# Routing weights of later expert pairs spread by DMA instead of TensorE

## The edit

For pairs from p = 9, 5, 3 and 6 on in turns 0 to 3, no `wbc_mm` is issued. Instead, per turn, TensorE transposes the weights in FP32, ACT copies them to SBUF, four DMAs write them to DRAM as 32 rows, and for each such pair two DMAs read a row each and broadcast it over 64 partitions of an SBUF tile. There are 12 tiles, 8 of them in the buffer of V and 4 of their own. VectorE multiplies two SBUF operands. Such pairs are weighed one step after their product instead of two. Of the first expert layer, the last down step comes at k = 36 instead of 38, and the first values and scores of attention move with it. Up products go on in two banks (`THIRD_FROM` is 17, `in_bank` is false). The casts of the attention weights are in six halves instead of five pieces, four of the low parts on GpSimd.

```diff
+SPREAD_FROM = (9, 5, 3, 6)
+THIRD_FROM = (17, 17, 17, 17)
-VALUES_AT = (30, 32, 35, 37)
-SCORES_AT = {35: 0, 36: 1, 38: 2}
+VALUES_AT = (30, 32, 34, 36)
+SCORES_AT = {34: 0, 35: 1, 36: 2}
+LOW_ON_DVE = (27, 29, 31, 33, 65, 66, 67)
+PIECES_ON_POOL = (2, 3, 4, 5)
+PIECES_LOW_AT = (9, 10, 11, 13, 14, 15)
+PIECES_AT = ((1, 8), (1, 9), (1, 11), (1, 12), (1, 13), (1, 14))
-W_CASTS = ((0, 0), (1, 0), (0, 1), (1, 1), (2, None))
+W_CASTS = ((0, 0), (1, 0), (2, 0), (0, 1), (1, 1), (2, 1))
...
+def spread(j):
+    turn, p = divmod(j, STEPS)
+    return p >= SPREAD_FROM[turn]
...
 def hidden_step(j):
-    at = min(j + LAG, TURNS * STEPS - 1 - left // 2)
+    lag = 1 if spread(j) or (p == 0 and turn > 0) else LAG
+    at = min(j + lag, TURNS * STEPS - 1 - left // 2)
...
 def down_step(j):
-    return hidden_step(j) + DOWN_LAG - runs_down
+    early = hidden_step(j) <= j + 1
+    at = max(hidden_step(j) + DOWN_LAG - (runs_down or early), split_step(j) + 1)
+    return at if j == WHOLE_DOWNS else max(at, down_step(j - 1))
...
+                def rows_to_dram(g):
+                    sp.wait_ge(rows_up, g + 1)
+                    for j in range(SUB):
+                        sp.dma_start(w_rows_dram[g * E:(g + 1) * E, j * P:(j + 1) * P],
+                                     left[j * E:(j + 1) * E, :]).then_inc(rows_out, 16)
+                    sp.wait_ge(rows_out, 16 * SUB * (g + 1))
...
+                def spread_weights(g, first, last):
+                    for p in range(max(first, SPREAD_FROM[g]), last + 1):
+                        k = g * STEPS + p
+                        before = tile_user_before(k)
+                        if before is not None:
+                            sp.wait_ge(hidden_up, routed(before))
+                        if g >= SEQS and tile_of(k) < V_TILES:
+                            sp.wait_ge(av_ps, 2 * HEAD_PAIRS)
+                        for e in range(2):
+                            row = g * E + 2 * (p - 1) + e
+                            sp.dma_start(w_tile(k)[e * I:(e + 1) * I, :],
+                                         w_rows_dram[row:row + 1, :].broadcast_to([I, T])).then_inc(w_tile_in[tile_of(k)], 16)
...
+                rows_to_dram(0)
+                spread_weights(0, 1, PAIRS)
                 sp.wait_ge(chunk_hi, len(CHUNKS))
...
                 sp.wait_ge(down_done, WHOLE_DOWNS)
                 for i in range(len(W_PIECES)):
                     sp.dma_start(staged_piece(i), dram["w_attn"][:, (i + 1) * WP:(i + 2) * WP]).then_inc(w_in[i], 16)
+                    if i == 0:
+                        rows_to_dram(1)
+                        spread_weights(1, 1, 8)
+                    if i == 1:
+                        spread_weights(1, 9, 11)
+                spread_weights(1, 12, PAIRS)
...
+                rows_to_dram(2)
+                spread_weights(2, 1, PAIRS)
+                rows_to_dram(3)
+                spread_weights(3, 1, PAIRS)
...
+                    nc.tensor.transpose(w_rows_ps(r), w_norm[:], ident[:])
...
-                    weighted = [j for j in at_step(hidden_step, k, layer) if j % STEPS > 0]
+                    weighted = [j for j in at_step(hidden_step, k, layer) if j % STEPS > 0 and not spread(j)]
...
                 def take_w_t(r):
                     act.wait_ge(w_t_in_ps, r + 1)
+                    copy(left[:], w_rows_ps(r)).then_inc(rows_up, 1)
...
                 def weigh(j):
                     dve.wait_ge(up_used, j + 1)
-                    dve.wait_ge(wbc_up, routed(j))
                     h = hidden_at(j)
-                    nc.vector.tensor_mul(h[:], h[:], wbc_bank(j)[:]).then_inc(hidden_up, 1)
+                    if spread(j):
+                        dve.wait_ge(w_tile_in[tile_of(j)], 32 * uses_of_tile(j))
+                        unweighted = up_bank(j) if in_bank(j) else h
+                        nc.vector.tensor_mul(product(j)[:], unweighted[:], w_tile(j)).then_inc(hidden_up, 1)
+                    else:
+                        dve.wait_ge(wbc_up, by_matmul(j))
+                        nc.vector.tensor_mul(h[:], h[:], wbc_bank(j)[:]).then_inc(hidden_up, 1)
```

More of the change, by code:

```diff
@@ L104, with by_matmul, tile_of, uses_of_tile @@
 EARLY_HIDDEN = 8
+SPREAD_FROM = (9, 5, 3, 6)
+V_TILES = 2 * KB
+OWN_TILES = 4
+W_TILES = V_TILES + OWN_TILES
+V_FIRST = (0, 2, 4, 6, 1, 3, 5, 7, 8, 9, 10, 11)
+OWN_FIRST = (8, 9, 10, 11, 0, 1, 2, 3, 4, 5, 6, 7)
+TILE_ORDER = (V_FIRST, V_FIRST, OWN_FIRST, OWN_FIRST)
+TILE_AT = ((1, 2), (3, 4))
+THIRD_FROM = (17, 17, 17, 17)
 W_T_AT = ((0, FIRST_WEIGHTED[0] - 1), (1, LAG), (3, 3))
 START_AT = (28, 30, 32, 34)
-VALUES_AT = (30, 32, 35, 37)
-SCORES_AT = {35: 0, 36: 1, 38: 2}
+VALUES_AT = (30, 32, 34, 36)
[4 more added lines that the diff above has]
+PIECES_AT = ((1, 8), (1, 9), (1, 11), (1, 12), (1, 13), (1, 14))
 GATES_AHEAD = (SEQS * STEPS, SEQS * STEPS + 1)
 W_PIECES = ("q", "k", "v")
-W_CASTS = ((0, 0), (1, 0), (0, 1), (1, 1), (2, None))
+W_CASTS = ((0, 0), (1, 0), (2, 0), (0, 1), (1, 1), (2, 1))
 def steps_under(cols):
     return -(-cols // W_STEP)
+def spread(j):
+    turn, p = divmod(j, STEPS)
+    return p >= SPREAD_FROM[turn]
+def by_matmul(k):
+    return sum(j % STEPS > 0 and not spread(j) for j in range(k + 1))
+def tile_of(j):
+    turn, p = divmod(j, STEPS)
+    return TILE_ORDER[turn][(p - SPREAD_FROM[turn]) % W_TILES]
+def uses_of_tile(j):
+    return sum(spread(i) and tile_of(i) == tile_of(j) for i in range(j + 1))
+def tile_user_before(j):
+    return max((i for i in range(j) if spread(i) and tile_of(i) == tile_of(j)), default=None)
 def hidden_step(j):
@@ L126, in hidden_step, with in_bank @@
     left = TURNS * STEPS - 1 - j
-    at = min(j + LAG, TURNS * STEPS - 1 - left // 2)
+    lag = 1 if spread(j) or (p == 0 and turn > 0) else LAG
+    at = min(j + lag, TURNS * STEPS - 1 - left // 2)
     return max(at, turn * STEPS + FIRST_WEIGHTED[turn] + (p - 1) // CATCH_UP) if turn in FIRST_WEIGHTED else at
+def in_bank(j):
+    return False
 def down_step(j):
@@ L150, in split_step @@
 def split_step(j):
-    return hidden_step(j) + 1 if j >= WHOLE_DOWNS else None
+    if j < WHOLE_DOWNS:
+        return None
+    at = hidden_step(j) + (hidden_step(j) > j + 1)
+    return at if j == WHOLE_DOWNS else max(at, split_step(j - 1))
 def splits(j):
@@ L163, in low_on_dve @@
 def low_on_dve(j):
-    return (SEQS * STEPS - 8 < j < SEQS * STEPS and j % 2 == 1) or j >= TURNS * STEPS - 3
+    return j in LOW_ON_DVE
 def bf16_bits(a):
@@ L255, in program, with w_tile @@
         v = sb("v", [P, KB, HEADS, D])
+        own_tiles = sb("own_tiles", [P, OWN_TILES, T])
+        def w_tile(j):
+            t = tile_of(j)
+            if t < V_TILES:
+                return v[:, t // 2, t % 2 * HP:(t % 2 + 1) * HP, :].rearrange("p h d -> p (h d)")
+            return own_tiles[:, t - V_TILES, :]
         stage = sb("stage", [P, HP * T + 2 * P_COLS])
@@ L270, in cast_from @@
             kind, half = W_CASTS[c]
-            if half is None:
-                return staged_piece(kind)
+            if kind == 2:
+                return staged_piece(kind)[:, half * HALF_PIECE:(half + 1) * HALF_PIECE]
             return staged_piece(kind)[:, half * HALF_PIECE:(half + 1) * HALF_PIECE].rearrange("p (a c) -> p a c", c=P)
@@ L276, in cast_to @@
             kind, half = W_CASTS[c]
-            if half is None:
-                return w_values(part)
+            if kind == 2:
+                return w_values(part)[:, half * HALF_PIECE:(half + 1) * HALF_PIECE]
             pairs = w[:, half * HP // 2 * PER_PAIR:(half + 1) * HP // 2 * PER_PAIR]
@@ L313, in up_bank, with product, up_user_before @@
                 return (up_ps[0], up_ps[1], wbc_ps, out_ps)[k % UP_BANKS]
-            return up_ps[k % 2]
+            g, p = divmod(k, STEPS)
+            return (up_ps + [wbc_ps])[k % 3] if p >= THIRD_FROM[g] else up_ps[k % 2]
+        def product(k):
+            return up_bank(k) if in_bank(k) and low_on_dve(k) else hidden_at(k)
+        def up_user_before(k):
+            return max(j for j in range(k) if up_bank(j) is up_bank(k))
         def wbc_bank(k):
@@ L348, in w_t_ps, with w_rows_ps @@
             return (qk_ps if r == 2 else misc_ps)[0:SPLIT * E, :].bitcast(BF16)
+        def w_rows_ps(r):
+            return (qk_ps if r == 2 else misc_ps)[:, 2 * P:3 * P]
         def x_tile(s):
@@ L353, in program @@
         w_saved_dram = nc.dram_tensor("w_split_scratch", [P, LENT], F32, kind="Internal").ap()
+        w_rows_dram = nc.dram_tensor("w_rows_scratch", [TURNS * E, T], F32, kind="Internal").ap()
         inv_dram = nc.dram_tensor("inv_scratch", [4 * KB, P], F32, kind="Internal").ap()
@@ L376, in program @@
         up_used, hidden_up, hi_up, lo_up = sem("up_used"), sem("hidden_up"), sem("hi_up"), sem("lo_up")
+        rows_up, rows_out = sem("rows_up"), sem("rows_out")
+        w_tile_in = [sem(f"w_tile_in{i}") for i in range(W_TILES)]
         down_done, tile_done = sem("down_done"), sem("tile_done")
@@ L527, in center_mm @@
```

(81 more changed lines are left out.)

1 line of the change is left out of this document (added).

## The program it belongs to

```python
x = x + 0.5 * ffn(layernorm(x))
x = x + attn(layernorm(x))          # 16 heads of 64, rotary, causal
x = x + 0.5 * ffn(layernorm(x))

def ffn(h):                         # 32 experts of width 64, 8 chosen per token
    topk_idx, topk_w = gate(h)      # sigmoid, 2 of 4 groups, top 8, normalized, * 2.5
    outs = einsum(silu(h @ wg[e]) * (h @ wu[e]), wd[e])   # for every expert e
    return sum over chosen e of topk_w * outs + shared_mlp(h)
```

## The kernel as it stood

| | |
|---|---|
| time, median of 3 (lowest to highest) | 382.32 us (381.19 to 382.72) |
| profiled execution: own time | 380.97 us |
| its span on the slowest core | 379.2 us |
| TensorE matmul busy | 356.4 us (94%) |
| VectorE busy | 263.2 us (69%) |
| ACT busy | 205.6 us (54%) |
| GpSimd busy | 167.0 us (44%) |
| DMA moved | 19.19 MB |

### One profiled run, no edit

One profiled execution on the slowest core, in us unless ns is written; L12 is line 12 of the kernel. 1 busy time (PEld: TensorE's weight loads), 2 busy tenths in 40 slices (PEclk: granted clock), 3 DMA queues, 4 the chain that ended last, 5 costly groups with the idle time before them and its releaser, 6 DMA issues.

```text
span 379.2 us, 6513 instructions; the slowest of 8 cores (375.7 to 379.2 us)
## 1 busy us (share of the span) xinstructions
PE 356.4 (94%) x2129; PEld 220.4 (58%) x2129; DVE 263.2 (69%) x786; ACT 205.6 (54%) x515; POOL 167.0 (44%) x135
## 2 busy tenths in 40 slices
PE   5998999999979899999999999999789999999996
PEld 3564555677655555545554555644445677776763
DVE  0595589648766877857887877879863456877465
ACT  3381222456545776647775786646792454445443
POOL 0307600455763445564555255453600456546651
PEclk9999999999998999999999999999989999999999
DMA  7930380400000111000111221311210000000000
GB/s 180 293 119 2 157 230 2 144 23 0 2 1 0 31 29 30 30 30 1 30 57 57 56 57 57 82 32 58 91 50 29 0 1 1 2 1 28 3 0 28
DMA packets 8577, 19.19 MB, mean 51 GB/s; under 512 B 1792, under 2 KB 2688, under 8 KB 8160
## 3 DMA queue, kind: packets, MB, share of 16 engines
q1 hardware_dynamic: 7824, 18.58, 16.6%
q10 hardware_dynamic: 720, 0.20, 0.2%
HBM read 15.04 MB, written 3.74 MB: 50 GB/s over the span
## 4 chain that ended last, share of the span: by engine, by line
PE 53%; DVE 10%; ACT 7%; issue 3%; POOL 2%; DVEq 0%; POOLq 0%
PE misc_ps L815 8%; PE weights_or_transposed L793 4%; PE up_or_scores L767 4%; ACT stage L1049 4%; PE misc_ps L828 4%; PE gate_or_scores L767 3%; PE out_or_transposed L514 2%; PE out_or_transposed L516 2%; PE out_or_transposed L515 2%; PE up_or_scores L514 2%; PE weights_or_transposed L654 2%; PE qk_ps L514 2%; PE up_or_scores L516 2%; PE up_or_scores L515 2%; PE gate_or_scores L514 2%
## 5 line engine op out<-in xcount | busy, mean ns | idle before, releaser
L1138 POOL TENSOR_TENSOR hidden_lo<-hidden,hidden_hi 128x512 fp32r<-128x512 f32 x44 | 57.2, 1300 | 89.1 <-ACT hidden_hi L997 87.0
L991 ACT ACTIVATE hidden<-gate_or_scores 128x512 f32<-128x512 f32 x60 | 35.9, 598 | 77.7 <-PE gate_or_scores L516 69.2
L1439 DVE TENSOR_TENSOR hidden<-hidden,up_or_scores 128x512 f32<-128x512 f32 x60 | 41.0, 685 | 38.4 <-PE up_or_scores L516 31.4
L1203 POOL TENSOR_TENSOR swapped<-swapped,rot_k 128x512 f32<-128x512 f32 x16 | 20.4, 1278 | 49.6 <-DVE swapped L1486 49.6
L1059 ACT COPY e_cols<-weights_or_transposed 128x512 f32<-128x512 f32 (+1 forms) x48 | 25.0, 521 | 27.7 <-PE out_or_transposed L793 27.7
L1418 DVE TENSOR_TENSOR hidden<-hidden,weights_or_transposed 128x512 f32<-128x512 f32 x53 | 36.1, 682 | 5.5 <-PE weights_or_transposed L654 5.5
L815 PE MATMUL misc_ps<-e_cols,v 128*64 128x512 f32 (+3 forms) x256 | 39.1, 448 | 0.0
L1497 DVE CUSTOM_DVE_ANT_0 up_or_scores<-up_or_scores,causal 128x256 f32<-128x256 f32 (+2 forms) x64 | 30.2, 524 | 7.1 <-PE up_or_scores L767 7.0
L1497 DVE CUSTOM_DVE_ANT_0 gate_or_scores<-gate_or_scores,causal 128x256 f32<-128x256 f32 (+2 forms) x64 | 30.2, 524 | 7.0 <-PE gate_or_scores L767 7.0
L997 ACT CAST hidden_hi<-hidden 128x512 fp32r<-128x512 f32 x51 | 31.1, 614 | 4.9 <-DVE hidden L1418 2.8
L1203 POOL TENSOR_TENSOR swapped<-swapped,rot_q 128x512 f32<-128x512 f32 x16 | 20.4, 1275 | 29.6 <-DVE swapped L1486 25.4
(11 more groups left out here) (226 smaller groups left out, 871.2 us busy)
## 6 DMA issues: line engine op xcount, KB each, us to landing
inv_bc<-inv_scratch SPq DMA_DIRECT2D x32, 128.0 KB, 3.0
w_split_scratch<-w SPq DMA_DIRECT2D x3, 1024.0 KB, 7.8
w<-w_split_scratch SPq DMA_DIRECT2D x12, 256.0 KB, 3.3
stage<-in_w_ffn SPq DMA_DIRECT2D x2, 768.0 KB, 13.8
stage<-in_w_attn SPq DMA_DIRECT2D x3, 512.0 KB, 7.0
stage<-in_w_ffn SPq DMA_DIRECT2D x2, 576.0 KB, 9.5
x<-in_x SPq DMA_DIRECT2D x2, 256.0 KB, 6.4
rot_q<-in_rot_q SPq DMA_DIRECT2D x1, 512.0 KB, 14.9
```

The costliest lines, as they stand in the source:

```text
L991: nc.scalar.activation(hidden_at(k)[:], gate_ps[k % 2][:], ACT.Silu).then_inc(silu_done, 1)
L1138: tt(lo[:], hidden_at(k)[:], hi[:].bitcast(F32), ALU.subtract).then_inc(lo_up, 1)
L1203: tt(swapped[kind][:], swapped[kind][:], rot[kind][:, T:], ALU.mult).then_inc(sin_up, 1)
L1439: nc.vector.tensor_mul(h[:], h[:], up_bank(k)[:]).then_inc(up_used, 1)
```

## A guess before measuring

The prediction took TensorE to set the pace in the four expert turns. Its terms, 10.5 - 1 - 1.5 + 1 - 1.5 = 7.5 us less, gave 374.8 us, range 369.5 to 380.

## Measured

The kernel now needs 0.55% less time.

| | before | after |
|---|---|---|
| time, median of 6 | 382.18 us | 379.73 us |
| ratio, 95% interval | | 0.9945 (0.9922 to 0.9968) |
| span of the slowest core | 379.2 us | 379.1 us |
| DVE busy | 263.2 us | 278.0 us |
| DMA moved | 19.19 MB | 31.26 MB |

What follows compares the result with a forecast made beforehand.

Steps and rivals of the forecast that it cites:

- VectorE's multiply stays, one each, reading SBUF instead of PSUM: Weighing of the 45 pairs in the four expert turns: one DVE multiply each remains, with no cost entered for the SBUF operand.
- the busiest stretch: Expert turns: DVE was said to have slack, busy 23.88 of 30 us there and less in other stretches.
- TensorE sets the pace, 45 matmuls at 0.234 us are 10.5 us: Four expert turns: TensorE bounds each step, so removing 45 of 64 weight matmuls at 0.234 us saves 10.5 us.
- 1.5 us of it lost in turn 0, where VectorE is full: Stretch from 50 to 65 us: DVE busy 14.29 of 15 us, TensorE 14.80, so about 1.5 us of gain lost.
- 1 us for the transposes and their copies: Added work: four FP32 transposes with an ACT copy each cost about 1 us.
- 1 us back from the run-down: Run-down of layer 1, which held TensorE for VectorE and GpSimd: two steps less give back 1 us.
- 1.5 us for late tiles: Weights through DRAM: attention weight transfers stand before the rows of turn 1 on the same queue, costing 1.5 us.
- the rival of 10 us of them: Turns 0 and 1: late tiles stall in-order VectorE for 10 us, kernel ends at 385 us; chance of slower 0.1.

## Review

### Why the prediction missed

**The main cause of the measured outcome:** the weighing now has both operands in SBUF, and such a multiply on VectorE is held up while GpSimd's subtraction runs and holds that one up in turn. That costs about 10.4 us, the lower clock that came with it on some cores included, and takes back most of what the rest of the change gives (12.2 us). Shown from both sides: with the product kept in PSUM and all else as changed, the kernel took 370.6 us, 3.2% less than before, and with nothing but that operand moved to SBUF in the old kernel, it took 393.8 us, 3.1% more. The Trainium skill, page "SBUF — State Buffer", section "Who interferes with whom", has the same rule: a VectorE instruction with two SBUF inputs contends with a GpSimd instruction that reads SBUF, and one with at most one SBUF input, outside the 2-port perf modes, does not. The traces agree: a held-up multiply with two SBUF operands took up to 1.81 us, and one with an operand in PSUM 0.70 us at most, whether GpSimd ran or not.

Step by step:

- **"VectorE's multiply stays, one each, reading SBUF instead of PSUM."** This is the step that failed. It was counted as nothing. The weighings went from 0.682 us on average to 0.897 us (31 of them) and 1.160 us (14), and at the end of turn 2 they closed a ring from GpSimd over VectorE and ACT back to GpSimd of 2.57 us a step. Before, a step took 2.34 us and TensorE set it. VectorE's busy share said nothing against it (23.88 of 30 us late in the kernel, which the forecast called the busiest stretch, though its own row from 50 to 65 us had 14.29 of 15): what counts is who may not run beside whom.
- **TensorE sets the pace, 45 matmuls at 0.234 us are 10.5 us.** The price is right: late in turn 3 of the changed kernel, and in turn 2 with the product in PSUM, a step takes 2.10 us, 0.24 less. But in turn 2 TensorE no longer set the pace. The stage from its p = 2 to turn 3 took 42.5 us at full clock (43.7 on cores whose clock was lowered there) against 40.5 before, with 3.3 us of matmuls fewer. When the 45 matmuls were issued again, unread, this stage took 43.8 us at full clock, 1.3 more, and the whole kernel 5.6 us more instead of 10.5.
- **1.5 us of it lost in turn 0, where VectorE is full.** The size is right: turn 0 gave 0.6 of 1.9 us, and no more with the product in PSUM. The reason given for it is not shown. With its eight matmuls issued again turn 0 took 46.6 us, 1.6 more than without them, so removing them did pay; the rest of the change made turn 0 longer by 1.0 us (46.6 against 45.6 before).
- **1 us for the transposes and their copies.** The start of turn 2 got 1.0 us longer, and just as much when only two pairs were spread by DMA and the transposes stayed, so the direction holds. The transposes of the other three turns were not separated.
- **1 us back from the run-down.** The run-down and attention took 173.9 us against 175.3, with the product in PSUM 171.9. A kernel with only two pairs spread by DMA, meant to have the run-down alone, also changed when the casts of the attention weights could begin and took 386.8 us, so the run-down's own share stays open.
- **1.5 us for late tiles, and the rival of 10 us of them.** Neither came. The broadcasts landed in 3.3 us and VectorE waited for no DMA in the trace of any core of the changed kernel. 12 MB more of DMA traffic cost nothing visible: the kernel with the product in PSUM moved as much and gained 12.2 us (3.19% of 382).

That the measured 379.7 us lie inside the range of 369.5 to 380 us is luck, as two errors partly cancelled. Without the hold-up the change is worth 12.2 us and not the 7.5 us of the sum, and the hold-up took 10.4 of them. Where the other 4.7 us come from is only in part shown. The 1.5 us for late tiles did not come. On core 0 the kernel with the product in PSUM was shorter than the kernel before by 0.5 us in turn 0, 3.2 in turn 1 (2.8 of them matmuls), 3.4 in the run-down and attention (1 was forecast) and 2.7 from turn 3 to the end (2.6 of matmuls), but by only 0.1 in turn 2 with its start, where 3.3 us of matmuls were taken away. That is 9.9 us on this core; the rest of the 12.2 us is in none of its stages. Why turn 2 gives so little even without the hold-up stays open: with its start it took 48.4 us before, 48.3 with the product in PSUM and all fourteen matmuls gone, and 48.0 in the kernel that spread only two pairs by DMA and had all fourteen.

### What to carry to other kernels

Here moving an operand of a VectorE multiply from PSUM to SBUF cost 10.4 us, because GpSimd worked on SBUF at the same time. Before doing it, look in the timeline at what GpSimd runs when the instruction comes, and keep one operand in PSUM if you can: in this kernel the bank was there, and one line gave the 10.4 us back. When work is taken off the engine that bounds, add up the ring of the others (here 0.55 + 0.62 + 1.30 us and the gaps) and compare it with the new, shorter step, as busy shares don't show it.

### What the runs showed of the hardware

- A 128x512 FP32 multiply with two SBUF operands that meets a GpSimd tensor operation of 128x512 already running ends 0.55 to 0.56 us after that one, whenever it began (24 of 26 that began while GpSimd ran, on core 4 of the changed kernel; 29 of 31 on core 0 of the old kernel with the operand moved). Three of the other four met GpSimd's small `rstd`, 128x4, and took 0.68 to 0.69 us, as if alone; the fourth met only the last 0.04 us of a `hidden_lo`. The wait is inside its busy time.
- It works the other way too: on the same core of the changed kernel 23 GpSimd operations of 128x512 began while such a weighing ran; they took 1.55 to 1.78 us, in place of 1.28 in the middle of the others, and ended 1.14 to 1.17 us after it. The same section of the Trainium skill says that issue order decides who blocks. The traces agree: the one that began second is the one that took longer.
- After TensorE had waited 1.64 us on core 0, it had a mean granted clock of 0.61 for 4 us; on core 4 of the same execution it waited 1.66 us in the same place, and the clock stayed at 1.00. The stage around it took 43.7 us on the first and 42.5 on the second.
